# Attention: three half-width PSUM banks each for scores and for maxima, one probability sum moved from GpSimd to TensorE, and the denominators inverted in a 128x8 layout

## The edit

GpSimd makes five sums, and TensorE takes tiles 6 and 7 by ones. Scores and maxima get three PSUM banks of 128x512 each; the exponentials are taken in halves of 128x512. ScalarE copies a head's outputs and denominators to SBUF (`od`) in the middle of the next head. A transfer gathers the 1024 denominators, one copy of each, into a tile of 128x8; VectorE inverts that; a transfer stores it to DRAM, another reads it back spread over 128x256, and VectorE multiplies one head later than before. The output goes out in one transfer where it took four.

```diff
-POOL_SUMS = (1, 2, 3, 4, 5, 6)
...
+SCORES = 2 * KT
+RING = SCORES + 1
+SCORE_BANKS = tuple(i % 3 for i in range(SLOTS * SCORES - 4)) + (0, 1, 0, 2)
+MAX_BANKS = tuple(i % 3 for i in range(SLOTS * RING))
+def last_use(banks, i):
+    return next(d for d in range(1, len(banks)) if banks[i - d] == banks[i])
+POOL_SUMS = (1, 2, 3, 4, 5)
...
-        inv = sb("inv", [P, Q])
+        od = [sb(f"od{s}", [P, 2, Q]) for s in range(SLOTS)]
+        few = [sb(f"few{i}", [P, KT]) for i in range(2)]
+        inv = [sb(f"inverse{i}", [P, Q]) for i in range(2)]
...
-        p_s = [ctx.enter_context(nc.psum_tensor(f"p_s{i}", [P, T], F32)) for i in range(2)]
-        p_m = [ctx.enter_context(nc.psum_tensor(f"p_m{i}", [P, HALF], F32)) for i in range(2)]
+        p_s = [ctx.enter_context(nc.psum_tensor(f"p_s{i}", [P, HALF], F32)) for i in range(3)]
+        p_m = [ctx.enter_context(nc.psum_tensor(f"p_m{i}", [P, HALF], F32)) for i in range(3)]
...
         def store(sp, r, s):
             u = r * SLOTS + s
             apart(sp, o_d, O0 + u + 1, passed)
-            for j in range(4):
-                sp.dma_start(o0[bass.ds(u, 1), :, j * Q:(j + 1) * Q].rearrange("o d t -> (o d) t"),
-                             ot[s % 2][j * DH0:(j + 1) * DH0, :]).then_inc(o_out[s % 2], 16)
+            sp.dma_start(o0[bass.ds(u, 1)].rearrange("o d (j q) -> (o j) d q", j=4), ot[s % 2][:, :]).then_inc(o_out[s % 2], 16)
+        def gather_sums(sp, r, s):
+            u = r * SLOTS + s
+            apart(sp, od_d, OD0 + u + 1, passed)
+            apart(sp, inv_d, INV0 + u - 1, passed)
+            sp.dma_start(few[s % 2][:, :], od[s][0:P:DH0, 1, :]).then_inc(few_in, 16)
+        def spread_inverses(sp, r, s):
+            u = r * SLOTS + s
+            apart(sp, inv_d, INV0 + u + 1, passed)
+            sp.dma_start(inv0[bass.ds(u, 1)].rearrange("o (p e) -> (o p) e", p=P), few[s % 2][:, :]).then_inc(inv_stored, 16)
+            apart(sp, inv_stored, ONE + (u + 1) * 16, passed)
+            apart(sp, o_d, O0 + u - 1, passed)
+            sp.dma_start(inv[s % 2][:, :], inv0[bass.ds(u, 1)].rearrange("o (j q) -> (o j) q", j=4).unsqueeze(1)
+                         .broadcast_to([4, DH0, Q])).then_inc(inv_in, 16)
...
-            with sp.Fori(0, LAST) as r:
+            def segment(r, s):
+                if exists(r, s, 2):
+                    rows_of_maxima(sp, *after(r, s, 2))
+                if not (isinstance(r, int) and r == 0 and s == 0):
+                    store(sp, *before(r, s))
+                if not (isinstance(r, int) and r == LAST):
+                    load(sp, r + 1, s)
+                gather_sums(sp, r, s)
+                spread_inverses(sp, r, s)
...
         @block.gpsimd
                     u = r * SLOTS + s
                     pool.wait_ge(den_d, DEN0 + u - 1)
                     for n, k in enumerate(POOL_SUMS):
-                        pool.wait_ge(probs_d, u * KT + k + 1)
+                        pool.wait_ge(probs_d, u * SCORES + 2 * k + 2)
...
+        def max_place(s, n):
+            return s * RING + (n if n < TURN else n + 1)
         def max_bank(s, n):
-            return p_m[(s + n + (n >= TURN)) % 2]
+            return p_m[MAX_BANKS[max_place(s, n)]]
+        def turn_place(s):
+            return (s + 1) % SLOTS * RING + TURN
+        def turn_bank(s):
+            return p_m[MAX_BANKS[turn_place(s)]]
+        def max_bank_read(pe, u, place):
+            at = place % RING - last_use(MAX_BANKS, place)
+            ago, at = (1, at + RING) if at < 0 else (0, at)
+            first = isinstance(u, int) and u == ago - 1
+            if at == TURN:
+                if not (first or (isinstance(u, int) and u == ago)):
+                    pe.wait_ge(max_parts, ONE + u - ago)
+            elif not first:
+                pe.wait_ge(max_read, (u - ago) * SCORES + (at if at < TURN else at - 1) + 1)
         def max_half(pe, r, s, n):
...
             pe.wait_ge(max_row, u + 1)
-            if exists(r, s, 1):
-                pe.wait_ge(max_read, (u + 1) * 2 * KT + TURN - 1)
+            max_bank_read(pe, u + 1, turn_place(s))
             nc.tensor.transpose(turn_bank(s)[0:KT, 0:P], rowmax[:, :], c["ident"][:, :]).then_inc(max_T, 1)
-        def turn_bank(s):
-            return p_m[(s + 1 + TURN) % 2]
+        def score_bank(s, k, h):
+            return p_s[SCORE_BANKS[s * SCORES + 2 * k + h]]
         def score(pe, r, s, k, h):
             u = r * SLOTS + s
             if k == 0 and h == 0:
                 pe.wait_ge(max_in, ONE + (u + 1) * 32)
-            g = u * KT + k
-            if h == 0 and not (isinstance(g, int) and g < 2):
-                pe.wait_ge(probs_d, g - 1)
+            read = u * SCORES + 2 * k + h - last_use(SCORE_BANKS, s * SCORES + 2 * k + h) + 1
...
+                pe.wait_ge(probs_d, read)
             cols, q = slice(k * P, (k + 1) * P), slice(h * HALF, (h + 1) * HALF)
-            mm = nc.tensor.matmul(p_s[k % 2][:, q], ka[s][:, cols], qa[s][:, q], start=True, stop=True)
-            if h == 1:
-                mm.then_inc(scores, 1)
+            nc.tensor.matmul(score_bank(s, k, h)[:, :], ka[s][:, cols], qa[s][:, q], start=True, stop=True).then_inc(scores, 1)
...
         def values(pe, r, s, k):
             u = r * SLOTS + s
-            pe.wait_ge(probs_d, u * KT + k + 1)
+            pe.wait_ge(probs_d, u * SCORES + 2 * k + 2)
             if k == 0:
-                pe.wait_ge(o_d, O0 + u - 1)
+                pe.wait_ge(od_d, OD0 + u - 1)
...
         @block.scalar
         def _(act):
-            with act.Fori(0, UNITS // SLOTS) as r:
+            def keep_outputs(r, s):
+                u = r * SLOTS + s
+                act.wait_ge(den_d, DEN0 + u + 1)
+                act.wait_ge(o_d, O0 + u - SLOTS + 1)
+                nc.scalar.copy(od[s][:, :, :], p_o[s % 2][:, :, :]).then_inc(od_d, 1)
+            def head(r, s):
+                u = r * SLOTS + s
+                for k in range(KT):
+                    if k == SLOTS and not (isinstance(u, int) and u == 0):
+                        keep_outputs(*before(r, s))
+                    act.wait_ge(pv_d, PV0 + (u - 1) * KT + k + 1)
+                    if k > len(POOL_SUMS):
+                        act.wait_ge(den_d, DEN0 + u)
+                    else:
+                        act.wait_ge(sum_p_d, SP0 + (u - 1) * len(POOL_SUMS) + 1 + (POOL_SUMS.index(k) if k else 0))
+                    for h in range(2):
+                        act.wait_ge(scores, u * SCORES + 2 * k + h + 1)
+                        nc.scalar.activation(probs[k][:, h * HALF:(h + 1) * HALF], score_bank(s, k, h)[:, :], ACT.Exp,
+                                             scale=ESCALE[:, 0:1]).then_inc(probs_d, 1)
+            act.sem_inc(od_d, OD0)
+            for s in range(SLOTS):
+                head(0, s)
+            with act.Fori(1, UNITS // SLOTS) as r:
                 for s in range(SLOTS):
...
-        def invert(dve, r, s, half):
+        def invert(dve, r, s):
             u = r * SLOTS + s
-            cols = slice(half * Q // 2, (half + 1) * Q // 2)
-            if half == 0:
-                dve.wait_ge(den_d, DEN0 + u + 1)
-                dve.wait_ge(o_d, O0 + u)
-            nc.vector.reciprocal(inv[:, cols], p_o[s % 2][:, 1, cols]).then_inc(inv_d, 1)
+            dve.wait_ge(few_in, ONE + (u + 1) * 16)
+            nc.vector.reciprocal(few[s % 2][:, :], few[s % 2][:, :]).then_inc(inv_d, 1)
         def normalise(dve, r, s):
             u = r * SLOTS + s
-            dve.wait_ge(inv_d, 2 * u + 2)
-            dve.wait_ge(o_out[s % 2], ONE + (r * (SLOTS // 2) + s // 2) * 64)
-            nc.vector.tensor_tensor(ot[s % 2][:, :], p_o[s % 2][:, 0, :], inv[:, :], ALU.mult).then_inc(o_d, 1)
+            dve.wait_ge(inv_in, ONE + (u + 1) * 16)
+            dve.wait_ge(o_out[s % 2], ONE + (r * (SLOTS // 2) + s // 2) * 16)
+            nc.vector.tensor_tensor(ot[s % 2][:, :], od[s][:, 0, :], inv[s % 2][:, :], ALU.mult).then_inc(o_d, 1)
...
-            def segment(r, s, last=None):
...
+            def segment(r, s, last=None, done=None):
                 ahead, coming = after(r, s, 2), after(r, s)
                 if exists(*coming):
                         split_maxima(dve, *coming)
                     if exists(*ahead):
                         half_max(dve, *ahead, n)
-                    if last is not None and n in (5, 7):
-                        invert(dve, *last, n // 2 - 2)
-                    if last is not None and n == 9:
-                        normalise(dve, *last)
+                    if done is not None and n == 4:
+                        normalise(dve, *done)
+                    if last is not None and n == 12:
```

More of the change, by code:

```diff
@@ L396, with attend @@
 TURN = 2
-POOL_SUMS = (1, 2, 3, 4, 5, 6)
-def attend(nc, c, q2, k2, v0, o0, W0, w, ESCALE):
+SCORES = 2 * KT
[5 more added lines that the diff above has]
+POOL_SUMS = (1, 2, 3, 4, 5)
+def attend(nc, c, q2, k2, v0, o0, inv0, W0, w, ESCALE):
     with ExitStack() as ctx:
@@ L426, in attend @@
```

(85 more changed lines are left out.)

## What the kernel has to compute

```python
q = (x @ Wq.T).reshape(b, t, N_HEADS, HEAD_DIM)
kv_latent = x @ Wkv_down.T
k = (kv_latent @ Wk_up.T).reshape(b, t, N_HEADS, HEAD_DIM)
v = (kv_latent @ Wv_up.T).reshape(b, t, N_HEADS, HEAD_DIM)
scores = jnp.einsum('bqhd,bkhd->bhqk', q, k) * scale
attn = jax.nn.softmax(scores, axis=-1)
out = jnp.einsum('bhqk,bkhd->bqhd', attn, v)
```

## Baseline

| | before |
|---|---|
| median of 3 runs | 2409.67 us (2407.31 to 2411.55) |
| the profiled execution, its time | 2405.44 us |
| its span | 2403.7 us |
| PE busy | 1788.5 us (74%) |
| POOL busy | 1617.9 us (67%) |
| DVE busy | 1616.3 us (67%) |
| ACT busy | 1122.6 us (47%) |
| mean granted TensorE clock | 0.878 of full speed |

### Profiler output for the unedited kernel

How to read it: one execution, slowest core, us unless ns; L and a number is a source line. 1 busy time by engine, 2 the same in 40 slices (tenths; PEclk the granted TensorE clock), 3 DMA queues, 4 the chain that set the end, 5 groups by cost and what they waited for, 6 DMA issues and landing times. The chain is left out here.

```text
span 2403.7 us, 46210 instructions
## 1 busy us (share of the span) xinstructions
PE 1788.5 (74%) x11537; PEld 948.1 (39%) x11537; DVE 1616.3 (67%) x4305; ACT 1122.6 (47%) x1761; POOL 1617.9 (67%) x1152
## 2 busy tenths in 40 slices
PE   7969989899898889889555459937777777200797
PEld 3423333333333333333355348824444444100697
DVE  5757888888888888887365544428888888640453
ACT  4625556565656665656344325522444444212243
POOL 0009999999999999999455543358888885236465
PEclk9969999999999999999655579968989999555899
DMA  5733111111111111111222233330000000122232
GB/s 165 242 123 111 44 44 42 43 44 44 41 39 43 44 44 44 44 43 28 67 82 74 78 111 124 125 129 21 19 20 20 17 17 9 40 76 92 83 103 67
DMA packets 136150, 159.19 MB, mean 66 GB/s; under 512 B 25721, under 2 KB 102528, under 8 KB 136096
## 3 DMA queue, kind: packets, MB, share of 16 engines
q1 hardware_dynamic: 120832, 128.12, 17.4%
q0 software_dynamic: 13824, 29.43, 3.8%
q10 hardware_dynamic: 1440, 1.06, 0.1%
HBM read 85.31 MB, written 73.71 MB: 66 GB/s over the span
## 5 line engine op out<-in xcount | busy, mean ns | idle before, releaser
L512 POOL TENSOR_TENSOR sum_p<-sum_p,probs 128x1024 f32<-128x1024 f32 x320 | 753.9, 2356 | 25.6 <-ACT probs L639 0.6
L644 DVE TENSOR_REDUCE halfmax<-p_m 128x1 f32<-128x512 f32 x1024 | 645.1, 677 | 186.9 <-PE p_m L531 185.5
L639 ACT ACTIVATE probs<-p_s,ESCALE 128x1024 f32<-128x1024 f32 x512 | 567.9, 1114 | 374.8 <-PE p_s L555 368.1
L531 PE MATMUL p_m<-ka,qa 96*128 96x512 f16 x1024 | 402.7, 394 | 101.1 <-DVE halfmax L644 72.4
L555 PE MATMUL p_s<-qa,ka 98*128 98x512 f16 x1024 | 392.0, 386 | 4.1 <-ACT probs L639 2.6
L562 PE MATMUL p_o<-probs,vh 128*32 128x256 f32 x4096 | 275.9, 387 | 0.4 <-ACT probs L639 0.4
L531 PEld LDWEIGHTS p_m<-ka,qa 96*128 96x128 f16 x1024 | 99.1, 97 | 374.1 <-DVE halfmax L644 313.7
L1535 PE MATMUL ln_p_cum<-ln_kv,c_tri 128*128 128x512 f32 (+1 forms) x384 | 167.2, 578 | 68.7 <-POOL ln_kv L1479 68.5
L1109 POOL DMA_INDIRECT xs<-r_xn,r_slot x128 | 125.7, 982 | 118.0 <-DVE r_slot L1068 70.6
L512 POOL TENSOR_TENSOR sum_p<-probs 128x1024 f32<-128x1024 f32 x64 | 150.0, 2344 | 81.0 <-ACT probs L639 81.0
L1193 ACT ACTIVATE e_h<-e_p_h,e_w 128x256 f32<-128x256 f32 x316 | 126.3, 474 | 158.1 <-PE e_p_h L1172 90.7
(11 more groups left out here) (299 smaller groups left out, 2786.4 us busy)
## 6 DMA issues: line engine op xcount, KB each, us to landing
e_xb<-xs SPq DMA_DIRECT2D x40, 257.0 KB
e_xb<-xs SPq DMA_DIRECT2D x78, 128.0 KB, 2.0
ys<-e_y SPq DMA_DIRECT2D x78, 128.0 KB, 1.9
v<-pj_v SPq DMA_DIRECT2D x8, 1024.0 KB, 5.0
qa<-q SPq DMA_DIRECT2D x64, 128.0 KB, 2.6
ka<-k SPq DMA_DIRECT2D x64, 128.0 KB, 2.6
vh<-v SPq DMA_DIRECT2D x64, 128.0 KB, 2.1
o<-ot SPq DMA_DIRECT2D x256, 32.0 KB, 1.5
```

Of the source, the lines that this page charges most:

```text
L512: nc.gpsimd.tensor_tensor(sum_p[s % 2][:, :], (sum_p[s % 2] if n else probs[0])[:, :], probs[k][:, :], ALU.add).then_inc(sum_p_d, 1)
L531: nc.tensor.matmul(max_bank(s, n)[:, :], qa[s][0:KA, (n // 2) * P:(n // 2 + 1) * P], ka[s][0:KA, (n % 2) * HALF:(n % 2 + 1) * HALF], start ...
L639: nc.scalar.activation(probs[k][:, :], p_s[k % 2][:, :], ACT.Exp, scale=ESCALE[:, 0:1]).then_inc(probs_d, 1)
L644: nc.vector.reduce_max(halfmax[s % 2][:, n % 2, n // 2:n // 2 + 1], max_bank(s, n)[:, :], AX.X).then_inc(max_read, 1)
```

## A guess before measuring

GpSimd bounded the stage before, TensorE after: 13.2 us plus 0.25 us of waits, 13.45 us a head, 1.92 x 63 = 121 us less. 2410 - 121 + 6 = 2295 us, 8 in 10 within 2235 to 2355.

## On the chip

Slower: a run takes 2.9% more time than it did.

| | before | after |
|---|---|---|
| median of all runs | 2410.1 us (10 runs) | 2481.59 us (9 runs, 2470.98 to 2485.34) |
| ratio | 1 | 1.0286, 95% interval 1.0264 to 1.0309 |
| span of the profiled execution | 2403.7 us | 2475.8 us |
| one head in mid-attention | 15.35 us | 16.14 us |

The kernel became slower by 2.9%. The last row is worked out from the starts of the row maxima, of which there is one per head: (1129.4 - 162.4) / 63 before and (1177.0 - 160.3) / 63 after.

A forecast was written before the change was run, and what follows sets the result against it.

The forecast's parts named there:

- The sum: Whole kernel: 1.92 us less a head over 63 heads, plus 6 us at the end: 2410 - 121 + 6 = 2295 us.
- GpSimd's fall to 11.8 us a head: Attention stage: one of six GpSimd sums of 2.35 us each goes, leaving 11.8 us a head where it was 14.12.
- VectorE's to about 10.8: Attention stage: VectorE loses two inversions of 0.947 us, from 12.6 to about 10.8 us a head.
- TensorE's 13.2: Attention stage: eight more matmul records at 67 ns, 0.54 us, take TensorE's own work from 12.7 to 13.2 us, then the longest.
- ScalarE's 11.7 us: Attention stage: sixteen halves at an interpolated 0.69 us and the new copy make 11.7 us; eight tiles took 8.9.
- I add 0.25 us of such waits: 13.45 us a head: TensorE in attention: fixed order still waits for banks, 0.25 us a head, giving 13.45 us.
- the order leaves about half a period between the copy and the inversion: Attention transfers: this slack, and as much again before the product, was why late transfers were held unlikely.
- The way to the other side: Attention's in-order queue: three transfers 3 us late every head stall VectorE; period 16 us, 2450 us; held unlikely, slower 0.08.
- some 6 us at the end: End of attention: the last head's way through two copies in DRAM adds some 6 us.

## Afterwards

### Why the prediction was wrong

The prediction said 2295 us and faster; the kernel took 2481.6 us and was 2.9% slower. The main cause of the measured outcome: VectorE's maximum of two 128x8 halves, both in SBUF, now starts after GpSimd's first sum of the head has begun and ends only when that sum ends. It takes 1.09 us at the median where it took 0.17, TensorE's transpose waits for it, and in three heads of four (48 of 63) TensorE's granted clock then falls to half of full speed for the products that follow. The fall is the larger part of the cost: a head in which the clock held took 14.88 us, less than the 15.35 before the change, one in which it fell mostly 16.3 to 16.9. With this one instruction written as a reduction over one operand and nothing else changed, the kernel took 2380.1 us, 0.9816 of the time before the change: from 2.9% slower to 1.8% faster.

The Trainium skill, page "SBUF — State Buffer", section "Who interferes with whom", has the rule: "A DVE instruction with two SBUF inputs contends with a GpSimd instruction that reads SBUF", and the order in which the two are issued decides which of them waits. The traces agree for the order that they show, VectorE second: the row maximum started at 609.26 us and ended at 610.24, the sum at 610.22, and so in 62 of 64 heads; the reduction over one operand took 171 ns in every head.

Point by point:

- The sum took as a head's length the work of the busiest engine, TensorE, and a little waiting. GpSimd's fall to 11.8 us a head, VectorE's to about 10.8 and TensorE's 13.2 were sized well: freed of these waits, with the multiplication of the product left out and the gather issued earlier, the kernel ran a head in 13.31 us (predicted 13.45) with TensorE busy 298.9 of 300 us, and took 2297.1 us. ScalarE's 11.7 us was too much: it was busy 192.38 of 300 us, 10.4 us a head, since the records of its halves overlap: each lasts 0.69 us, but four in a row take 2.43. Nothing hung on it.
- The step that failed is "I add 0.25 us of such waits: 13.45 us a head". A head took 16.14 us, 2.9 us over the 13.2. The term held waits for banks alone and none between VectorE and GpSimd. Before the change the two met rarely, not because they could not: in 49 of 64 heads the row maximum fell into a gap between GpSimd's sums (607.53 us, between 606.93 and 608.87), and in the other 15 it met only the last 0.4 us of one. In the changed kernel it starts 1.4 us after the first sum.
- The clock was taken as 1.00, which the window before the change showed. It was 0.92 after. Of the 1.80 us a head that the reduction over one operand gave back (16.14 to 14.34 us), 0.54 lies between the heads in which the clock held and 14.34; most of the other 1.26 is the clock, averaged over all heads (their waits differed by some tenths of a microsecond too). A cleaner price comes from the kernel with the gather issued earlier, where the transpose waited 1.31 us in every head: 15.2 us where the clock held, 16.5 to 16.8 where it fell.
- "[...] the order leaves about half a period between the copy and the inversion" was true of the two instructions, but not of the gather between them. The copy ends at 616.32 us and the inversion starts at 623.56, but the gather is issued only at 621.64, behind the store and the five loads, and VectorE waited 0.84 us a head for it. With the gather issued ahead of them the kernel took 2489.75 us, 1.0277 of the time before the change where it was 1.0286, no better: what VectorE won it lost inside the same sum, its row maximum growing to 2.06 us. Only once the row maximum no longer waited did the earlier gather pay, 14.34 to 14.18 us a head, 2380.1 to 2367.4 us.
- The way to the other side that the prediction named was late transfers, a period of 16 us and 2450 us. The period came out at 16.14, by another mechanism: VectorE waited for the spread inverses in only 4 heads of 64.
- The "some 6 us at the end" for the last head's way through DRAM were some 3 us: from the last row maximum to the last product it took 33.0 us before and 35.8 after.
- Three banks for scores were not the main cause: with three kept, the reduction alone made the kernel faster than before the change. With four for scores and two for maxima it took 2544.4 us (1.0502), but that took a bank from the maxima, so a fourth bank by itself was not measured.
- The new layout of the inverses made a second such instruction. The product used to read one operand from PSUM; it now has both in SBUF. In the changed kernel it starts in a gap of GpSimd in 61 of 64 heads (0.42 us at the median). With the row maximum and the gather mended it starts inside a sum in 63 of 64: 1.74 us, 14.18 us a head; with one operand in its place, 0.41 us and 13.31 us a head.

What stays open: 22 of the 72 us by which the spans differ lie behind the attention. From the last product to the end it took 1241 us before and 1263 after (2403.7 - 1162.5 and 2475.8 - 1212.7), in code that was not changed; about 2 us of it stand before the next stage's first matmul (9.0 and 10.8 us after the last product), 8 in the routing that follows. The kernel before the change with only the reduction put in took 1249 us there, and the five variants of the changed kernel 1262 to 1282 us, so part of it may be chance or the chip, and part seems to go with the change; what it is was not found. The closeness of 2297 us to the predicted 2295 is in part luck: the heads were 9 us quicker than forecast (0.14 x 63), the later stages 21 us slower (1262.4 for 1241.3).

Why TensorE's clock fell in three heads of four and held in the fourth was not isolated either. The length of the one wait does not decide it: with the gather issued earlier the transpose waited 1.31 us in every head and the clock still fell in 48 stretches of 63; with four banks for scores and two for maxima it waited as long and the clock fell in 18 of 63. Shown is that it held in 61 of 63 once the row maximum did not wait.

### What to carry to other kernels

An engine's sum of work is a floor, not a time. A wait of about 1 us on TensorE can cost more than itself, if the granted clock falls behind it: look at the clock head by head, and not at its mean. List each VectorE instruction that has two operands in SBUF, see whether GpSimd is in a long instruction when it starts, and count the whole remainder of that instruction as a wait, however small the first is; a change that shifts phases can switch such a wait on without touching the instruction. A reduction over one operand, or one operand left in PSUM, avoids it.

### What the runs showed of the hardware

- A VectorE maximum of two 128x8 operands in SBUF took 0.17 us alone and up to 2.22 us when it started inside a GpSimd sum of 2.34 us; it ended 0.02 to 0.03 us after that sum. GpSimd's sums kept their means of 2.344 and 2.356 us from before the change. The same maximum as a reduction over 128x16 took 0.17 us in all 64 heads, in 62 of them inside a sum.
- The same product of 128x256 took 0.41 to 0.43 us with one operand in PSUM, in all 64 heads, of which 62 started inside a GpSimd sum (GpSimd was busy 92% of the time), and 1.74 us at the median with both operands in SBUF beside one busy 83%.
- TensorE's granted clock went from 1.00 to 0.50 within a head after it had idled 1.08 us before the transpose (busy 0.36 us of that microsecond), and back to 1.00 within 4 us. In another kernel the wait was 1.31 us in every head, and the clock held in one head of four.
- Exponentials of 128x512 from PSUM lasted 0.69 us each, but four in a row took 2.43 us, as their records overlap.
